# Placing the scores for maxima by a table of step lengths, in a two-layer transformer kernel

## The chip, the cores and the metric

One core of a Trainium2 chip runs the whole program. The metric is the device time of one execution in microseconds (us); lower is better.

## The reference

Input x is 16 sequences x 512 tokens x 256 features, float32. Four residual blocks follow each other, each on a layer-normalised x:

```python
x = x + attn0(_layernorm(x))   # 16 heads of 16, rotary, causal window of 128 tokens
x = x + moe(_layernorm(x))     # 8 experts, top 2: silu(x W1a) * (x W1b) @ W2, gates from a softmax
x = x + attn1(_layernorm(x))   # 16 heads of 16, xpos rotation, full causal, biases
x = x + (_layernorm(x) @ (ternary(weight) * scale).T)
# in both attentions: softmax(q k^T * scale + mask) v, then an output projection
```

## The kernel before, in words

The program has three stages: a first attention pipeline (function `pipeline`, with `routed` set), the experts, and a second attention pipeline (the same function, with `mixed` set).

A pipeline works on one sequence a turn, with the stages of several sequences overlapped. In turn i the engines finish the attention of sequence i (main steps), compute the score maxima of sequence s = i + 1, project q and k of sequence m = i + 2, and do the output projection and what follows for sequence o = i - 1. Turns run from -2 to B + 1, with B = 16. The whole order is worked out when the program is built: `turn(i)` gives each step a position between 0 and 1 within its turn, `merged` sorts them, and the resulting list `order` is walked once by every engine, which takes the instructions that are its own. A position is therefore no time. It fixes only the order in each engine's queue, and a wait holds up all that stands behind it on that engine.

The steps, by name:

- `T`: TensorE computes transposed scores of sequence i with the maximum already subtracted (L1114) and adds the mask (L991); ScalarE takes the exponential (L625). Two PSUM banks alternate. There are 28 a turn in the first pipeline (widths 256 and 128), 44 in the second (512 down to 128).
- `PV`: TensorE multiplies the exponentials with v (L1132). `sums`, `flip`, `scale`: ScalarE copies the result, TensorE transposes it back, VectorE divides by the sums.
- `S`: TensorE computes scores of sequence s (L1088), VectorE takes their row maxima (L874, L879). Two banks alternate: the score matmul of step k waits for the maximum of step k - 2. There are NS = 28 or 44 a turn, NSG = 7 or 11 for each of the 4 head groups.
- `minus`: VectorE splits the maxima into two bf16 parts (stage 0, L889 and L891); TensorE transposes them, ScalarE copies them and SyncE stores them next to q (stage 1).
- `norm`, `turn`, `project`, `rope`, `part`, `store`, `stack`: for sequence m, the layer norm on ScalarE, transposes on TensorE with a split into high (ScalarE) and low parts (VectorE, L845), projection (L986), rotation on VectorE and GpSimd, splitting into bf16 parts on GpSimd and ScalarE, and the way through DRAM into the layout of the scores. `v` and `vcopy` make v for sequence s.
- `back`, `out`, `add`, `stats2`, `aggr2`, `norm2`, `turn2`: for sequence o, the transposed attention output (L1146), the output projection (L1155), the residual and the second layer norm.
- First pipeline only: `score`, `exp2`, `gates` (20 groups of small VectorE operations), `place` route each token to two experts; `scatter` writes 8 x 128 rows a turn into the experts' input with GpSimd's indirect DMA (L505). `fetch`, `high`, `rest`, `keep` split the experts' weights into two parts, in 24 chunks through one buffer `ws`: SyncE loads one, ScalarE rounds it (L552), GpSimd subtracts (L475), SyncE stores both. A fetch waits until the chunk before it is stored.
- Second pipeline only: `gather` fetches each token's two expert outputs with GpSimd's indirect DMA (L513), `mix` adds them to x on VectorE (L717), `stats` and `aggr` start the layer norm of the next sequence, `shift` adds a bias to x on GpSimd (L540), `last` and `final` are the ternary layer.

The score step of TensorE and the indirect DMA of the scatter, before:

```python
pe.wait_ge(max_done, max(0, at - 1))                 # S: two banks, VectorE frees them
pool.wait_ge(rows_done, r + 1)                       # scatter: rows of sequence r are known
pool.indirect_dma_start(xs, ..., rn[r % 2][:, t, :], None)
```

## Time and profile before

| | |
|---|---|
| median of 3 runs | 3077.3 us (3073.93 to 3078.19) |
| the profiled execution | 3078.42 us, span 3076.7 us |
| TensorE, VectorE, ScalarE, GpSimd busy | 83%, 59%, 45%, 30% of the span |
| mean granted TensorE clock | 0.920 |
| first exponential of sequence 0, first pipeline | 102.0 us |
| first exponential of sequence 0, second pipeline | 1948.9 us |

The span runs from the first to the last instruction of the execution that was profiled. Busy time of TensorE counts matmuls whose ends are modelled, so a busy TensorE is not at its peak. The granted clock is a share of full speed, 2.4 GHz; at 0.5 the engine runs at 1.2 GHz. In the profile TensorE is PE (PEld its weight loads), VectorE is DVE, ScalarE is ACT, GpSimd is POOL and SyncE is SP. "Idle before" is an engine's idle time ahead of an instruction, with what ended it.

### The profile page before, as it was taken

How to read it: one execution, taken by the hardware profiler on the slowest of the kernel's cores; microseconds unless marked ns; L12 is line 12 of the kernel's file. 1: busy time of each engine (PE TensorE's matmuls, PEld its weight loads, DVE VectorE, ACT ScalarE, POOL GpSimd, SP SyncE). 2: the span in 40 equal slices, each digit the busy share in tenths (PEclk: the TensorE clock that was granted, in tenths of full speed). 3: DMA queues.
4: the chain of work that ended last, by engine and by line, in shares of the span. 5: the costliest groups of instructions: out<-in, count | busy, mean ns of one | idle time of the engine just before them, and what ended most of it. 6: DMA issues, size and time to landing. Idle time of an engine off the chain costs nothing. (4 is left out here: it accounts for less than half of the span.)

```text
span 3076.7 us, 51310 instructions
## 1 busy us (share of the span) xinstructions
PE 2544.8 (83%) x17745; PEld 1729.2 (56%) x17918; DVE 1829.5 (59%) x5704; ACT 1377.2 (45%) x2419; POOL 927.0 (30%) x863
## 2 busy tenths in 40 slices
PE   3788888788887849999999954788888888888887
PEld 2455555555555538888888853344545444544443
DVE  3667776667766434444444434777666766667751
ACT  2455544455454513333333311355555555555554
POOL 3444544445434210000000014433333333433300
PEclk7899989889899969999999976799999999999998
DMA  4655566555654166777777643444443333333320
GB/s 125 204 182 172 178 201 185 172 167 163 207 151 125 59 240 238 256 249 248 258 239 260 238 162 110 129 129 119 133 124 111 110 111 114 113 118 118 117 70 15
DMA packets 261846, 493.73 MB, mean 160 GB/s; under 512 B 25608, under 2 KB 192904, under 8 KB 251656
## 3 DMA queue, kind: packets, MB, share of 16 engines
q1 hardware_dynamic: 243736, 437.07, 45.2%
q0 software_dynamic: 17904, 54.02, 5.2%
q8 instruction: 117, 1.92, 0.3%
q14 instruction: 89, 0.73, 0.1%
HBM read 301.48 MB, written 188.35 MB: 159 GB/s over the span
## 5 line engine op out<-in xcount | busy, mean ns | idle before, releaser
L625 ACT ACTIVATE a_pr<-a_bank 128x512 f32<-128x512 f32 (+1 forms) x1152 | 643.6, 574 | 729.9 <-PE a_bank L991 530.4
L879 DVE CUSTOM_DVE_ANT_0 a_junk<-a_bank,a_smask 128x256 bf16<-128x256 f32 (+3 forms) x1536 | 657.3, 462 | 414.9 <-PE a_bank L1088 396.9
L1088 PE MATMUL a_bank<-a_kst,a_qst 96*128 96x256 bf16 (+3 forms) x2048 | 455.6, 296 | 179.5 <-DVE a_nmax L879 125.0
L1114 PE MATMUL a_bank<-a_qst,a_kst 98*128 98x256 bf16 (+3 forms) x2048 | 437.9, 290 | 20.3 <-ACT a_pr L625 18.9
L1088 PEld LDWEIGHTS a_bank<-a_kst,a_qst 96*128 96x128 bf16 x2048 | 166.9, 100 | 430.1 <-DVE a_nmax L879 221.9
L1132 PE MATMUL a_bank<-a_pr,a_va 128*32 128x256 f32 (+3 forms) x4096 | 356.9, 421 | 44.5 <-ACT a_pr L625 23.4
L1389 PE MATMUL e_bank<-e_xh,e_w 128*128 128x512 f32 x1248 | 391.4, 395 | 1.4 <-DVE e_xl L1370 1.4
L991 PE MATMUL a_bank<-a_mask,a_identb 128*128 128x128 bf16 (+2 forms) x979 | 286.3, 292 | 0.0
L1114 PEld LDWEIGHTS a_bank<-a_qst,a_kst 98*128 98x128 bf16 x2048 | 183.1, 101 | 137.4 <-ACT a_pr L625 62.7
L1389 PEld LDWEIGHTS e_bank<-e_xh,e_w 128*128 128x128 f32 x1248 | 229.7, 189 | 48.9 <-DVE e_xl L1370 1.8
L1389 PE MATMUL e_bank<-e_xl,e_w 128*128 128x512 f32 x624 | 246.7, 395 | 0.0
L1333 ACT ACTIVATE e_sa<-e_bank,e_b 128x512 f32<-128x512 f32 x156 | 107.5, 689 | 289.9 <-PE e_bank L1389 288.2
L1311 POOL DMA_DIRECT2D ys<-e_yt x39 | 29.5, 757 | 679.5 <-DVE e_yt L1351 662.1
L1362 DVE SCALAR_TENSOR_TENSOR e_gf<-e_bank,e_b,e_sa 128x512 f32<-128x512 f32 x156 | 117.2, 751 | 195.4 <-ACT e_sa L1333 195.4
L1403 PE MATMUL e_bank<-e_w,e_gh 128*128 128x256 f32 x1248 | 222.0, 278 | 2.9 <-DVE e_gl L1366 2.9
L505 POOL DMA_INDIRECT xs<-e_rn,e_row x128 | 126.4, 988 | 264.4 <-DMA a_kst<-a_parts_dram 160.7
L1403 PEld LDWEIGHTS e_bank<-e_w,e_gh 128*128 128x128 f32 x1248 | 193.2, 190 | 4.8 <-DVE e_gl L1366 3.4
L1132 PEld LDWEIGHTS a_bank<-a_pr,a_va 128*32 128x32 f32 x4096 | 84.2, 110 | 182.1 <-ACT a_pr L625 97.6
L1403 PE MATMUL e_bank<-e_w,e_gl 128*128 128x256 f32 x624 | 173.7, 278 | 0.0
L1366 DVE TENSOR_TENSOR e_gl<-e_gf,e_gh 128x512 fp32r<-128x512 f32 x156 | 108.0, 693 | 109.8 <-ACT e_gh L1338 109.8
L874 DVE TENSOR_REDUCE a_nmax<-a_bank 128x2 f32<-128x512 f32 (+1 forms) x192 | 130.1, 685 | 69.5 <-PE a_bank L991 69.5
L533 POOL TENSOR_TENSOR a_parts<-a_qk,a_parts 128x1024 bf16<-128x1024 f32 x64 | 139.1, 2174 | 92.2 <-ACT a_parts L600 91.9
(171 smaller groups left out, 4682.5 us busy)
## 6 DMA issues: line engine op xcount, KB each, us to landing
e_w<-ws_dram SPq DMA_DIRECT2D x39, 2048.0 KB, 9.2
a_parts_dram<-a_parts SPq DMA_DIRECT2D x224, 256.0 KB, 3.7
a_qst<-a_parts_dram SPq DMA_DIRECT2D x128, 384.0 KB, 8.2
a_kst<-a_parts_dram SPq DMA_DIRECT2D x128, 384.0 KB, 9.4
e_w<-ws_dram SPq DMA_DIRECT2D x39, 1024.0 KB, 6.0
a_parts_dram<-a_parts SPq DMA_DIRECT2D x32, 768.0 KB, 3.7
ws_dram<-a_ws SPq DMA_DIRECT2D x24, 1024.0 KB, 5.0
e_xg<-xs SPq DMA_DIRECT2D x39, 512.0 KB, 6.7
```

Of the source, the lines that this page charges most:

```text
L505: pool.indirect_dma_start(xs, bass.IndirectOffsetOnAxis(ap=row[r % 2][:, k, t:t + 1], axis=0), rn[r % 2][:, t, :], None).then_inc(scattere ...
L533: nc.gpsimd.tensor_tensor(parts[:, a, 2], qk[:, a], parts[:, a, 1], ALU.subtract)\
L625: nc.scalar.activation(pr[b][:, h:h + per, :], TB_[at % 2][:, 0:per * w].rearrange("p (h w) -> p h w", h=per), ACT.Exp, scale=scale).then_ ...
L874: last = nc.vector.tensor_reduce(nmax[:, qb, g * HG + h:g * HG + h + per], SB_[at % 2][:, 0:per * w].rearrange("p (h w) -> p h w", h=per), ...
L879: last = nc.vector.tensor_tensor_reduce(junk[:, at % 2, j * w:(j + 1) * w], SB_[at % 2][:, j * w:(j + 1) * w], smask[:, T - w:T], scale=-1 ...
L991: return nc.tensor.matmul(out, identb[:, :], rhs, start=False, stop=True, skip_group_check=True)
L1088: last = nc.tensor.matmul(out[:, j * w:(j + 1) * w], q[0:ROWS, hh, qb * P:(qb + 1) * P], k[0:ROWS, hh, k0:k0 + w], start=not whole or j == ...
L1114: nc.tensor.matmul(out[:, j * w:(j + 1) * w], k[0:AUG, hh, b * P:(b + 1) * P], q[0:AUG, hh, q0:q0 + w], start=(j == 0), stop=False, skip_g ...
L1132: last = nc.tensor.matmul(PVB[32 * j:32 * (j + 1), q0:q0 + w], va[i % 2][:, b, (g * HG + j) * VW:(g * HG + j) * VW + 32], pr[b][:, j, :], ...
L1362: nc.vector.scalar_tensor_tensor(gf[f % 2][:, :], BB[f % 2][:, :], b1[s.slot][:, FC + f:FC + f + 1], sa[f % 2][:, :], ALU.add, ALU.mult).t ...
L1389: last = nc.tensor.matmul(out[:, :], first(s.slot, low)[:, kc, col:col + P], x[s.slot][:, kc, :], start=(p == 0), stop=(p == 3 * KC - 1))
L1403: last = nc.tensor.matmul(YB[n][:, (t % 2) * D:(t % 2 + 1) * D], x[s.slot][:, f, t * P:(t + 1) * P], second(s.slot, low)[:, f, :], start=( ...
```

## The change

Positions in `turn` change, and three smaller things with them. A new function `scores_by_load` places the `S` steps of the turns from 0 on: it walks the other steps in order, adds up their lengths on TensorE and on VectorE from a table, and puts a score step behind a TensorE step wherever VectorE's share of its total has not run ahead of TensorE's share. Most other steps move a little; `gates`, `mix`, `gather`, `stats` and `shift` move more. The weight chunks get a table `CHUNKS`. A scatter waits for the exponentials that stand ahead of it in the order. The second gathers of sequence 0 write to `xn`, on semaphores of their own.

```diff
--- before.py
+++ after.py
@@ -144,11 +144,47 @@
             at += c
         return out
 
+    def tensor_cost(st):
+
+        if st[0] == "PV":
+            return 7 * p_width[st[3]] // 4
+        if st[0] == "minus":
+            return 220 * st[3]
+        return {"T": 440, "v": 2800, "turn": 440, "project": 2800, "flip": 440, "back": 440, "out": 870, "turn2": 440,
+                "last": 870, "score": 1800, "place": 350}.get(st[0], 0)
+
+    def vector_cost(st):
+
+        if st[0] == "minus":
+            return 370 * (1 - st[3])
+        return {"scale": 680, "add": 690, "stats": 420, "stats2": 420, "aggr": 380, "aggr2": 380, "turn": 690,
+                "rope": 1450, "mix": 480, "final": 750, "gates": 270}.get(st[0], 0)
+
+    def maxima_cost(n):
+
+        _, _, per, _, w = s_steps[n]
+        return 690 if per > 1 and not window else per * (100 + 5 * w // 4)
+
+    def scores_by_load(rest, s):
+
+        rest = sorted(rest, key=lambda timed: timed[0])
+        tensor_all = sum(tensor_cost(st) for _, st in rest) + 300 * NS
+        vector_all = sum(vector_cost(st) for _, st in rest) + NG * sum(maxima_cost(n) for n in range(NSG))
+        tensor, vector, k, out = 0, 0, 0, []
+        for at, st in rest:
+            tensor += tensor_cost(st)
+            vector += vector_cost(st)
+            if tensor_cost(st) and at > 0.02 and k < NS \
+                    and (vector + maxima_cost(k % NSG) / 2) * tensor_all <= tensor * vector_all:
+                out.append((at, ("S", s, k // NSG, k % NSG)))
+                tensor, vector, k = tensor + 300, vector + maxima_cost(k % NSG), k + 1
+        return out + [(0.985, ("S", s, n // NSG, n % NSG)) for n in range(k, NS)]
+
     def turn(i):
         s, m, o = i + 1, i + 2, i - 1
         out = []
         if 0 <= i < B:
-            out += [(0.05, ("minus", i, 1, 0)), (0.205, ("minus", i, 1, 1))]
+            out += [(0.05, ("minus", i, 1, 0)), (0.19, ("minus", i, 1, 1))]
             main = main_steps(i)
             out += main
             done = {st[2]: pos for pos, st in main if st[0] == "PV" and st[3] == NT - 1}
@@ -157,59 +193,64 @@
                 if g < NG - 1:
                     out += [(done[g] + 0.035, ("flip", i, g)), (done[g] + 0.055, ("scale", i, g))]
         if 0 <= o < B:
-            out += [(0.02, ("flip", o, NG - 1)), (0.04, ("scale", o, NG - 1)), (0.065, ("back", o, 0)),
-                    (0.08, ("back", o, 1)), (0.10, ("out", o, 0)), (0.12, ("out", o, 1)), (0.13, ("add", o, 0)),
-                    (0.145, ("add", o, 1))]
-            if routed:
-                out += [(0.16 + 0.02 * t, ("stats2", o, t)) for t in range(NT)] + [(0.235, ("aggr2", o))]
-            else:
-                out += [(0.155 + 0.015 * t, ("stats2", o, t)) for t in range(NT)] + [(0.21, ("aggr2", o))]
+            out += [(0.02, ("flip", o, NG - 1)), (0.04, ("scale", o, NG - 1)), (0.08, ("back", o, 0)),
+                    (0.105, ("back", o, 1)), (0.13, ("out", o, 0)), (0.15, ("out", o, 1)), (0.155, ("add", o, 0)),
+                    (0.175, ("add", o, 1))]
+            out += [(0.185 + 0.015 * t, ("stats2", o, t)) for t in range(NT)] + [(0.235, ("aggr2", o))]
             if routed:
                 out += [(0.28 + 0.02 * t, ("norm2", o, t)) for t in range(NT)]
-                out += [(0.15, ("y", o)), (0.50, ("turn2", o, 0)), (0.52, ("turn2", o, 1)), (0.58, ("score", o)),
-                        (0.66, ("exp2", o)), (0.79, ("place", o))]
-                out += [(0.615 + 0.0175 * k, ("gates", o, k)) for k in range(20)]
+                out += [(0.18, ("y", o)), (0.54, ("turn2", o, 0)), (0.56, ("turn2", o, 1)), (0.64, ("score", o)),
+                        (0.789, ("exp2", o)), (0.873, ("place", o))]
+                out += [(0.76 + 0.0112 * k, ("gates", o, k)) for k in range(20)]
             else:
-                out += [(0.235 + 0.015 * t, ("norm2", o, t)) for t in range(NT)]
-                out += [(0.31, ("turn2", o, 0)), (0.325, ("turn2", o, 1)), (0.37, ("last", o, 0)), (0.385, ("last", o, 1)),
-                        (0.40, ("final", o, 0)), (0.415, ("final", o, 1)), (0.42, ("y", o))]
+                out += [(0.255 + 0.015 * t, ("norm2", o, t)) for t in range(NT)]
+                out += [(0.355, ("turn2", o, 0)), (0.37, ("turn2", o, 1)), (0.41, ("last", o, 0)), (0.42, ("last", o, 1)),
+                        (0.435, ("final", o, 0)), (0.445, ("final", o, 1)), (0.45, ("y", o))]
         if routed and 0 <= i - 2 < B:
-            out += [(0.115 + 0.014 * k, ("scatter", i - 2, k)) for k in range(2 * NT)]
+            out += [(0.165 + 0.024 * k, ("scatter", i - 2, k)) for k in range(2 * NT)]
         if routed:
-            for j, at in ((2 * i, 0.06), (2 * i + 1, 0.40)):
-                if 0 <= j < NE * NW // WCOLS:
-                    out += [(at, ("fetch", j)), (at + 0.2, ("high", j)), (at + 0.21 + j % 2 * 0.02, ("rest", j)),
-                            (at + 0.24 + j % 2 * 0.05, ("keep", j))]
+            for j, (at_turn, at) in enumerate(CHUNKS):
+                if at_turn == i:
+                    out += [(at, ("fetch", j)), (at + 0.14, ("high", j)), (at + 0.145, ("rest", j)), (at + 0.17, ("keep", j))]
             if i == B:
                 out.append((0.03, ("pads",)))
         if 0 <= s < B:
-            lo, hi = 0.03, 0.97
-            out += [(lo + (hi - lo) * (k + 0.5) / NS, ("S", s, k // NSG, k % NSG)) for k in range(NS)]
-            out += [(0.01, ("v", s)), (0.035, ("vcopy", s, 0)), (0.055, ("vcopy", s, 1)), (0.54, ("minus", s, 0, 0)), (0.68, ("minus", s, 0, 1))]
-        for n, at in ((m, -0.5),) * (m == 0) + ((m + 1, 0.55 if routed else 0.435),) * (0 <= m + 1 < B):
-            out.append((at, ("load", n)))
+            out += [(0.01, ("v", s)), (0.035, ("vcopy", s, 0)), (0.055, ("vcopy", s, 1))]
+        for n, back in ((m, 1), (m + 1, 0)):
+            if not 0 <= n < B or n == m and m and not mixed:
+                continue
             if mixed:
+                steps = [(0.48, ("load", n)), (1.07, ("aggr", n))]
                 for t in range(NT):
-                    out += [(at - 0.165 + 0.025 * t, ("gather", n, 0, t)), (at + 0.125 + 0.02 * t, ("mix", n, 0, t)),
-                            (at + 0.135 + 0.025 * t, ("gather", n, 1, t)), (at + 0.285 + 0.02 * t, ("mix", n, 1, t)),
-                            (at + 0.365 + 0.02 * t, ("stats", n, t))]
-                out.append((at + 0.465, ("aggr", n)))
+                    first = 0.69 + 0.01 * t if n == 1 else 0.36 + 0.02 * t
+                    steps += [(first, ("gather", n, 0, t)), (0.775 + 0.03 * t, ("mix", n, 0, t)),
+                              (0.80 + 0.03 * t if n else 0.44 + 0.02 * t, ("gather", n, 1, t)), (0.92 + 0.022 * t, ("mix", n, 1, t)),
+                              (1.0 + 0.015 * t, ("stats", n, t))]
             else:
-                out += [(at + 0.25 + 0.02 * t, ("stats", n, t)) for t in range(NT)] + [(at + 0.33, ("aggr", n))]
+                steps = [(0.55, ("load", n)), (0.88, ("aggr", n))] + [(0.80 + 0.02 * t, ("stats", n, t)) for t in range(NT)]
+            out += [(at - back, st) for at, st in steps if n == 0 and back or n and int(at) == back]
         if biases and 0 <= m < B:
-            out.append((0.50, ("shift", m)))
+            out.append((0.26 if m else 0.99, ("shift", m)))
         if biases and m == 0:
             out.append((0.22, ("bias",)))
         if mixed and s == 0:
             out.append((0.0, ("quantise",)))
         if 0 <= m < B:
-            out += [(0.03 + 0.02 * t, ("norm", m, t)) for t in range(NT)]
-            out += [(0.18 if mixed else 0.20, ("turn", m, 0)), (0.195 if mixed else 0.215, ("turn", m, 1))]
+            out += [(0.12 + 0.015 * t if mixed else 0.125 + 0.015 * t, ("norm", m, t)) for t in range(NT)]
+            out += [(0.205, ("turn", m, 0)), (0.22, ("turn", m, 1))]
             for a in range(2):
-                p = 0.24 + 0.19 * a if mixed else 0.27 + 0.13 * a
+                p = 0.265 + 0.19 * a if mixed else 0.27 + 0.13 * a
                 out += [(p, ("project", m, a)), (p + 0.04, ("rope", m, a, 0)), (p + 0.065, ("rope", m, a, 1)),
                         (p + 0.15, ("part", m, a, 0)), (p + 0.21, ("part", m, a, 1)), (p + 0.27, ("store", m, a))]
-            out += [(0.70 + 0.04 * g, ("stack", m, g)) for g in range(NG - 1)] + [(1.0, ("stack", m, NG - 1))]
+            out += [(0.735 + 0.04 * g, ("stack", m, g)) for g in range(NG - 1)] + [(1.0, ("stack", m, NG - 1))]
+        if 0 <= s < B:
+            if i >= 0:
+                scores = scores_by_load(out, s)
+            else:
+                scores = [(0.03 + 0.94 * (k + 0.5) / NS, ("S", s, k // NSG, k % NSG)) for k in range(NS)]
+            half = scores[NS // 2 - 1][0] + 0.01
+            out += scores + [(max(half, 0.575 if mixed else 0.70), ("minus", s, 0, 0)),
+                             (max(half + 0.08, 0.68 if mixed else 0.78), ("minus", s, 0, 1))]
         return out
 
     order = []
@@ -218,6 +259,7 @@
     bank_use = counted([st for st in order if not (st[0] in ("turn", "out", "turn2", "last") and st[2])],
                        ("v", "turn", "project", "out", "turn2", "score", "last"))
     flip_use = counted([st for st in order if st[0] != "minus" or st[3]], ("flip", "back", "minus"))
+    exps_before = {st: sum(other[0] == "T" for other in order[:n]) for n, st in enumerate(order) if st[0] == "scatter"}
 
     ctx = ExitStack()
     with ctx:
@@ -360,6 +402,7 @@
         ws_loaded, high_done, rest_done, ws_stored = (sem(n) for n in ("ws_loaded", "high_done", "rest_done", "ws_stored"))
@@ -502,6 +545,7 @@
                         pool.wait_ge(padded, 16 * NE)
                     if r + 3 < B:
                         pool.wait_ge(stack_loaded[(r + 3) % 2][NG - 1], 32 * ((r + 3) // 2 + 1))
+                    pool.wait_ge(exp_done, exps_before[st])
                     pool.indirect_dma_start(
                         xs, bass.IndirectOffsetOnAxis(ap=row[r % 2][:, k, t:t + 1], axis=0),
                         rn[r % 2][:, t, :], None).then_inc(scattered[r % 2], 16)
@@ -509,11 +553,13 @@
                     m, k, t = st[1:]
                     if (m, k, t) == (0, 0, 0):
                         pool.wait_ge(index_loaded, 32)
-                    pool.wait_ge(mixed_in, max(0, NT * (2 * m + k - 1) + t + 1))
+                    ahead = (m, k) == (0, 1)
+                    if not ahead:
+                        pool.wait_ge(mixed_in, max(0, NT * (2 * m + k - 1) + t + 1))
                     pool.indirect_dma_start(
-                        yg[:, t, :], None, ys,
+                        (xn if ahead else yg)[:, t, :], None, ys,
                         bass.IndirectOffsetOnAxis(ap=yrow[:, k, m * NT + t:m * NT + t + 1], axis=0))\
-                        .then_inc(gathered[t], 16)
+                        .then_inc(gathered_ahead[t] if ahead else gathered[t], 16)
                 elif st[0] == "rope" and st[3] == 1:
                     m, a = st[1:3]
                     at = 2 * m + a
@@ -709,13 +755,17 @@
                     x = xt[m % RING]
                     if t == 0:
                         dve.wait_ge(x_loaded[m % RING], 16 * (m // RING + 1))
-                    dve.wait_ge(gathered[t], 16 * (2 * m + k + 1))
+                    ahead = (m, k) == (0, 1)
+                    if ahead:
+                        dve.wait_ge(gathered_ahead[t], 16)
+                    else:
+                        dve.wait_ge(gathered[t], 16 * (2 * m + k if m else 1))
                     if (m, k, t) == (0, 0, 0):
                         dve.wait_ge(index_loaded, 32)
                     if k:
                         dve.wait_ge(mixed_in, NT * 2 * m + t + 1)
                     nc.vector.scalar_tensor_tensor(
-                        x[:, t, :], yg[:, t, :], gate[:, k, m * NT + t:m * NT + t + 1], x[:, t, :],
+                        x[:, t, :], (xn if ahead else yg)[:, t, :], gate[:, k, m * NT + t:m * NT + t + 1], x[:, t, :],
                         ALU.mult, ALU.add).then_inc(mixed_in, 1)
                 elif st[0] == "stats2":
                     o, t = st[1:]
@@ -1168,6 +1218,10 @@
 WCOLS = 2 * FF
 
 
+CHUNKS = [(-1, 0.25), (-1, 0.60)] + [(i, 0.13) for i in range(B - 2)] \
+    + [(i, 0.02 + 0.18 * n) for i in (B - 2, B - 1) for n in range(4)]
+
+
 def turns_of_two(fori, step, count):
 
     step(None, Seq(None, 0))
```

## Rows read from the trace of the kernel before

**Rows 1.** Busy time and clock by turn (window; engines busy (x instructions); clock, DMA)
```profile
149.20:206.40 57.20, 50.77 (x422) 32.76 (x428) 44.27 (x198) 32.56 (x58) 21.92 (x18) 0.97 0.69 206
...
464.20:528.80 64.60, 52.69 (x421) 34.38 (x427) 44.48 (x198) 32.45 (x57) 29.73 (x26) 0.92 0.59 183
...
916.60:979.20 62.60, 52.17 (x422) 34.32 (x428) 41.66 (x190) 30.61 (x56) 23.25 (x20) 0.95 0.43 130
979.20:1029.30 50.10, 40.88 (x364) 24.73 (x368) 31.72 (x179) 24.26 (x45) 9.56 (x12) 0.93 0.22 64
1029.30:1067.70 38.40, 32.81 (x286) 18.77 (x291) 12.59 (x56) 21.61 (x42) 10.65 (x13) 0.96 0.12 42
1948.90:2012.00 63.10, 52.16 (x386) 27.87 (x391) 44.55 (x114) 33.90 (x62) 25.66 (x22) 0.93 0.43 125
2442.50:2514.20 71.70, 61.08 (x439) 34.98 (x442) 49.19 (x126) 38.47 (x72) 27.15 (x25) 0.95 0.41 119
2872.50:2942.10 69.60, 60.75 (x439) 35.22 (x442) 41.49 (x110) 38.20 (x71) 17.50 (x13) 0.95 0.34 100
```

**Rows 2.** Timeline of ScalarE in turn 6 (start, length, operation, idle before)
```profile
479.63 0.60 ACT L625 ACTIVATE a_pr<-a_bank 128x512 f32<-128x512 f32 x1 [3.06 <-PE a_bank L991]
481.05 0.59 ACT L590 CAST a_xh<-a_bank 128x512 fp32r<-128x512 f32 x1 [0.83 <-remote]
```

**Rows 3.** Timeline of TensorE, the same stretch
```profile
476.12 0.38 PE L991 MATMUL a_bank<-a_mask,a_identb 128*128 128x512 bf16 x1
```

**Rows 4.** Timeline of GpSimd, the same stretch, last of eight scatters
```profile
481.42 0.96 POOL L505 DMA_INDIRECT xs<-e_rn,e_row  x1 [0.30 <-issue]
```

**Rows 5.** Timeline of ScalarE in turn 1, the same steps
```profile
161.23 1.26 ACT L625 ACTIVATE a_pr<-a_bank 128x512 f32<-128x512 f32 x2 [0.73 <-PE a_bank L991]
```

**Rows 6.** VectorE by line and form in turn 6 (count, busy us, mean ns)
```profile
L757 DVE TENSOR_TENSOR a_ge<-a_bs 128x256 f32<-128x256 f32 x1 | 1.7, 1673 | 0.0
...
L755 DVE TENSOR_TENSOR a_gt<-a_bs 128x256 f32<-128x256 f32 x1 | 0.4, 418 | 0.0
```

**Rows 7.** Two stretches around dips of TensorE (columns as rows 1)
```profile
2490.50:2500.50 10.00, 5.20 (x26) 2.05 (x27) 8.64 (x17) 3.70 (x7) 8.53 (x6) 0.66 0.29 93
...
191.20:200.20 9.00, 7.20 (x65) 3.51 (x65) 8.86 (x45) 2.90 (x5) 1.28 (x1) 0.81 1.02 355
```

**Rows 8.** Timeline of VectorE, second pipeline, 2489.9 to 2499 us
```profile
2490.56 2.01 DVE L717 SCALAR_TENSOR_TENSOR a_xt<-a_yg,a_gate,a_xt 128x256 f32<-128x256 f32 x1
...
2493.59 2.67 DVE L717 SCALAR_TENSOR_TENSOR a_xt<-a_yg,a_gate,a_xt 128x256 f32<-128x256 f32 x1
...
2496.65 0.47 DVE L717 SCALAR_TENSOR_TENSOR a_xt<-a_yg,a_gate,a_xt 128x256 f32<-128x256 f32 x1
```

**Rows 9.** Timeline of GpSimd, the same stretch
```profile
2489.94 2.35 POOL L540 TENSOR_TENSOR a_xt<-a_xt,a_boa 128x1024 f32<-128x1024 f32 x1
...
2493.84 2.13 POOL L529 TENSOR_TENSOR a_qk<-a_qk,a_parts 128x1024 f32<-128x1024 f32 x1
2496.53 0.97 POOL L513 DMA_INDIRECT a_yg<-ys,a_yrow  x1 [0.56 <-DVE a_xt L717]
```

**Rows 10.** Waits of TensorE, turn 2442.5 to 2514.2 (us, times, longest)
```profile
PE a_bank L1088 <- DVE a_nmax L879: 4.9, 3, 2.5
PE a_bank L1146 <- ACT a_ot L641: 1.5, 1, 1.5
PE a_bank L1018 <- DVE a_rt L859: 1.3, 2, 0.7
```

**Rows 11.** Weight chunks by line (duration ns least/median/most, first and last start)
```profile
L552 ACT CAST a_ws<-a_ws x24: 1027/1052/1084, 113.4 to 830.7; 128x1024 fp32r<-128x1024 f32 x24
L475 POOL TENSOR_TENSOR a_ws<-a_ws x24: 2361/2392/2533, 114.5 to 836.9; 128x1024 fp32r<-128x1024 f32 x24
```

**Rows 12.** Landing of the 24 chunk fetches, line L407
```profile
DMA to landing us min/median/max: 3.3/8.0/13.3
```

**Rows 13.** Landing of the 24 chunk stores, line L412
```profile
DMA to landing us min/median/max: 4.3/5.0/6.6
```

**Rows 14.** Timeline of GpSimd ahead of the second pipeline's first store
```profile
1874.84 2.34 POOL L540 TENSOR_TENSOR a_xt<-a_xt,a_boa 128x1024 f32<-128x1024 f32 x1
```

1 line of the change is left out of this document (added).

## The prediction

> **What bounds the kernel now.** I read the page first: three stages, two attention pipelines with the experts between them. The change touches only the order of steps in the pipelines. I then cut the pipelines at the first exponential of each sequence and read each turn by itself. In rows 1 the reader is to see that no engine is full: a middle turn of the first pipeline takes 64.6 us with TensorE busy 52.7 and VectorE 44.5, one of the second 71.7 us with 61.1 and 49.2 [rows 1]. The 11 turns from 206.4 to 916.6 us average 64.6, the 12 from 2012.0 to 2872.5 average 71.7 [rows 1]. What is lost is TensorE's waiting, and after a wait its granted clock falls to 1.2 GHz. So I looked where it idles: three places.
>
> First, in the first pipeline, near the eight row scatters that GpSimd issues. A mask matmul begins at 476.12 [rows 3], but the exponential that needs it starts at 479.63, and the next ScalarE instruction, also released by finished matmuls, only 1.42 later [rows 2]; scatters run all that time [rows 4]. In turn 1, which has no scatters yet, this exponential and the one before it follow back to back [rows 5]. That turn takes 57.2 us, the next 64.6: the scatters cost 7.4 us a turn, whatever the mechanism. Then, still in this pipeline, the routing arithmetic ("gates") stands between maxima: a compare takes 1.67 us where its like takes 0.42 [rows 6], and TensorE idles 1.8 of 9 us in turn 1, at a mean clock of 0.81 [rows 7].
>
> Third, in the second pipeline: two mixes take 2.01 and 2.67 us, the first beside GpSimd's "shift", another takes 0.47 [rows 8, 9]. The maxima stand behind them, and the score matmuls wait 4.9 us a turn for maxima [rows 10].
>
> **The change part by part.** (a) *Scores and maxima.* They stood evenly over 0.03 to 0.97 of a turn. Working the new function through for a middle turn puts the 28 of the first pipeline between 0.032 and 0.675, 13 of them before 0.2, and the 44 of the second between 0.022 and 0.904. All gates now come after the last maximum (0.76 to 0.973). In the second pipeline the four second mixes do too; behind the four first ones (0.775 to 0.865) stand three maxima. No score matmul can then wait for a gate, and few for a mix. Worth in the first pipeline: 1.8 us idle, and 0.38 of 9 us, 3.4 us, at half clock, in which about 3.2 us of matmuls would take 1.6 [rows 7]: 3.4, I take 3.5. In the second, 10 us hold 5.2 busy at a mean clock of 0.66 [rows 7], so 6.8 us at half clock with some 3.8 of the busy time; undisturbed these matmuls need 5.2 - 1.9 = 3.3, the dip costs 6.7. I take 5.5, since exponentials pace that stretch too; bounds 2 and 6.7.
>
> (b) *Steps spread.* "back" moves to 0.08 and 0.105, "turn2" behind "rope" by 0.02 more; their waits are 1.5 and 1.3 us in the second pipeline [rows 10]. I take 2 of 2.8 there, 1 in the first; bounds 0 and all.
>
> (c) *Mixes beside gathers.* The mixes leave the tensor operations ("shift" goes from 0.50 to 0.26) and stand among the second gathers. A mix inside a gather's span took 0.47, the gather 0.97, both as usual [rows 8, 9]: cost 0. The Trainium skill (SBUF — State Buffer, section "SBUF: two separate sides") warns that GpSimd cannot write the descriptors of its DMAs while VectorE holds the shared port pair in a 2-port mode. By that rule four gathers would come up to 4 x 0.48 = 1.9 us later, 25 us over the stage and about 2945 in all; the row shows no such hold.
>
> (d) *New waits.* In the second pipeline the statistics move into the next turn (aggregate at 0.07), and ScalarE's "norm" at 0.12 waits for GpSimd's four small operations after them; queued behind it are exponentials, for which T and PV matmuls wait. Some 13 VectorE instructions stand ahead of the aggregate in the turn, at about the mix's 0.47 [rows 8] 6 us; with 2 for GpSimd, an assumption, that is 8, and 0.12 of 65 is 7.8: I take 1 us a turn, bounds 0 and 4. In the first pipeline "place" at 0.873 waits for gates 0 to 7, and ScalarE's "exp2" for gate 2: 1.2 us together, bounds 0 and 4.
>
> (e) *Scatters.* They are spread from 0.014 to 0.024 of a turn, and each waits for the exponentials ordered before it. Behind it on GpSimd stand the next scatters, the second layer norm's arithmetic, "rest" and "rope". What a held-back scatter costs no row shows. From one side nothing is left of 7.4; from the other, every TensorE completion in its stretch keeps the 1.42 us spacing (below). Spacing lets finished work drain in between, so I take half: 3.7 gained.
>
> (f) *Weight chunks.* One a turn instead of two, two in turn -1, and four each in turns 14 and 15. One buffer makes a chain: fetch 3.3, copy 1.05, subtract 2.4, store 5.0, with some 0.4 of handing on 12.2 us [rows 11 to 13]. Four at 0.18 of a turn: turn 14 took 50.1, so 9.0 apart, turn 15 took 38.4, so 6.9 [rows 1]. ScalarE stands at "high" until the fetch landed, exponentials queue behind it, SyncE at the next fetch. Three spacings each: 3 x 3.2 + 3 x 5.3 = 25.5 us, and the first fetch may land late. I take +25, bounds 5 and 38. Nothing covers it, as the last turns have little other work. Turn -1: +2.
>
> (g) *Start of the second pipeline.* The second gathers of sequence 0 go to another buffer and need not wait; "shift" (2.34 us) and the next sequence's gathers (five at 0.97) leave GpSimd's chain ahead of the first store [rows 9, 14]: 2.3 + 4.9 = 7.2. With 2 for the earlier gathers I take 9, bounds 0 and 15.
>
> **Sum.** First pipeline, per turn: 3.5 + 1 + 3.7 - 1.2 = 7.0, so 57.6 us; 12 turns with scatters give 84, turn 1 gives 3. Second: 5.5 + 2 - 1 = 6.5, so 65.2; 12 turns give 78, turns 0 and 13 about 5 each. Total: 84 + 3 + 78 + 10 + 9 - 25 - 2 = 157. The profiled execution took 3078.4 (span 3076.7), 1.1 above the median of the three runs: 3078.4 - 157 - 1.1 = 2920.
>
> **Rivals.** *The scatters' loss stays.* The gate might space them and free nothing: 12 x 3.7 = 44 less gain, 2965. For it: a scatter is no shorter than before. Against: in rows 2 the loss comes from eight in a row. By a rule of the Trainium skill (SBUF — State Buffer, "Who interferes with whom") TensorE and ScalarE wait for no other engine at the memory; then scatters could not hold up matmuls at all, moving them would give nothing, and this rival's 2965 would hold. The 57.2 against 64.6 speaks against that reading. Chance 0.14.
>
> *The dips move.* If VectorE is late for "aggr" and ScalarE stands at "norm" some 4 us, TensorE idles and falls to 1.2 GHz there: the second pipeline gains nothing, nor the first at its gates ("place"). Left: 12 x 3.5 = 42, + 9 + 3 - 27 = 27, so 3051. For it: the chain mix, gather, mix, statistics, aggregate is now short of slack. Against: VectorE is busy only 49 of 71.7. Chance 0.12.
>
> *Slower: waiting scatters stretch the slow completions.* Between 0.165 and 0.333 I count 21 TensorE completions. At 1.42 each they take 30 us, against 9.7 for that part of a 57.6 us turn: 20 us a turn. The turn is then 57.2 - 3.3 + 20 = 74, 12 x 9.4 = 113 worse; with the rest (-3 - 78 - 10 - 9 + 27) about 40 slower, 3118. It decides once the routed turn passes 70.7, a scatter cost of about 17. Against: the second pipeline's gathers are spaced, and in rows 8 work runs on beside one. Chance 0.09.
>
> *More.* With scatters free the first turn goes to 54, and the second, at 59.2 of full-clock busy time, to 61: 12 x 3.6 + 12 x 4.2 = 94 more, 2826. Chance 0.13.
>
> **Numbers.** My forecast has 0.52, with a range of its own of 2870 to 2960. Leaving out the slower case, most of the moved dips and the best of "more" gives 2840 to 3030. 0.2% is about what a measurement of this kernel can tell from no change. Slower: 0.09 and a little of the moved dips, 0.10; within it 0.03; faster 0.87.
>
> **What would show it.** Turns near 57.6 and 65.2 between first exponentials; no granted clock of 0.5 at 0.75 of a turn in the second pipeline; mixes at 0.47; compares at 0.42; scatters with gaps, and exponentials among them; turns 14 and 15 longer than 50.1 and 38.4, with ScalarE waiting for fetches. I am wrong if turns stay at 64 and 71, if a new dip stands at "norm" or "place", or if the scatters' stretch grows.

## The result: 1.9% slower, and the profile after

The changed kernel takes 3134.6 us (median of 9 runs, 3115.2 to 3146.6) against 3076.7 of the kernel before (10 runs): ratio 1.0189, 95% interval 1.0165 to 1.0212. The forecast was 2920 with a range of 2840 to 3030, and 0.10 for slower. The profiled execution took 3150.7 us, its span is 3149.1, 72.4 more than before. Of the executions below, one of e7 (3231.9 us) and two of e14 (3118.6 and 3124.8) count as slow runs and are left out of the times and ratios. Cut at the first exponential of each sequence, as in [rows 1], most of the difference lies here:

| stretch | before | after |
|---|---|---|
| first exponential of the first pipeline at | 102.0 | 109.5 |
| turns 0 and 1 | 47.3, 57.2 | 55.9, 62.1 |
| turns 2 to 13, mean | 64.40 | 64.40 |
| turns 14 and 15 | 50.1, 38.4 | 59.0, 51.5 |
| last exponential to first of the second pipeline | 881.2 | 887.7 |
| turns 1 to 12 of the second pipeline, mean | 71.71 | 73.02 |

The rest, some 7 us, lies in turns 0 and 13 to 15 of the second pipeline. The twelve turns of each mean are the steady ones and are used for every kernel below ("routed turn", "second turn"). By turn, in the columns of [rows 1]: turn 1, turn 5, turns 14 and 15, then two turns of the second pipeline.

```profile
165.40:227.50 62.10, 50.74 (x421) 32.80 (x427) 39.79 (x198) 32.10 (x56) 19.17 (x17) 0.97 0.48 145
...
422.30:487.10 64.80, 51.97 (x421) 33.51 (x427) 39.73 (x198) 32.04 (x57) 27.23 (x25) 0.95 0.50 152
...
1000.30:1059.30 59.00, 45.53 (x364) 26.52 (x368) 32.87 (x180) 28.21 (x49) 18.95 (x16) 0.83 0.47 158
1059.30:1110.80 51.50, 38.20 (x286) 21.32 (x291) 11.59 (x48) 25.71 (x46) 18.98 (x16) 0.80 0.41 146
...
2280.20:2355.40 75.20, 63.58 (x439) 36.79 (x442) 46.45 (x126) 37.59 (x72) 26.94 (x25) 0.91 0.39 112
...
2428.00:2496.40 68.40, 58.35 (x439) 34.82 (x442) 46.45 (x126) 37.40 (x72) 26.96 (x25) 1.00 0.44 124
```

VectorE has less to do in every turn (39.7 us against 44.5, 46.5 against 49.2), and the slow compares and mixes of [rows 6] and [rows 8] are gone: over the twelve turns the compare that took 1.67 us takes 0.42, and no mix takes over 0.49. TensorE's work has the same count, and the turn is no shorter. Second turns now vary from 68.4 to 75.3, with the granted clock between 1.00 and 0.91. So the waits of TensorE over twelve turns must have changed hands. The view of its waits (us in total, times, longest), first pipeline, before:

```profile
PE a_bank L986 <- DVE a_xl L845: 45.0, 12, 5.6
PE a_bank L1088 <- DVE a_nmax L879: 27.6, 38, 1.6
PE a_bank L1146 <- ACT a_ot L641: 18.5, 12, 1.5
```

The same view after; the negated maxima (a_nmt) and the exponentials (a_pr) have taken over:

```profile
PE a_bank L1164 <- DMA a_qst<-a_nmt: 46.6, 12, 4.7
PE a_bank L1182 <- ACT a_pr L671: 44.3, 36, 3.4
PE a_bank L1138 <- DVE a_nmax L929: 18.5, 28, 1.1
PE a_bank L1036 <- DVE a_xl L895: 11.5, 12, 1.5
```

Second pipeline, before:

```profile
PE a_bank L1088 <- DVE a_nmax L879: 58.8, 36, 2.5
PE a_bank L1146 <- ACT a_ot L641: 17.8, 12, 1.5
PE a_bank L1018 <- DVE a_rt L859: 16.1, 24, 0.7
PE a_bank L1088 <- DVE a_nmax L874: 13.5, 24, 0.7
PE a_bank L1114 <- ACT a_pr L625: 10.5, 24, 0.7
PE a_bank L1132 <- ACT a_pr L625: 5.2, 24, 0.2
```

and after:

```profile
PE a_bank L1164 <- ACT a_pr L671: 42.0, 42, 2.9
PE a_bank L1182 <- ACT a_pr L671: 27.7, 39, 1.4
PE a_bank L1138 <- DVE a_nmax L924: 21.7, 28, 2.1
PE a_bank L1036 <- DVE a_xt L787: 13.3, 12, 1.1
PE a_bank L1068 <- DVE a_rt L909: 10.7, 12, 0.9
```

Of the 58.8 + 13.5 = 72.3 us that score matmuls waited for maxima, 21.7 are left. But T and PV matmuls wait 42.0 + 27.7 = 69.7 us for exponentials where it was 15.7. Three places show waits that the change brought or lengthened. At the end of turn 5 SyncE issues the negated maxima behind four of the stack loads, and the first T matmul of the next sequence waits for them with nothing else in hand (timelines of SyncE and TensorE):

```profile
477.29 0.34 SPq L486 DMA_DIRECT2D a_qst<-a_parts_dram  x1
...
478.60 0.43 SPq L486 DMA_DIRECT2D a_kst<-a_parts_dram  x1
479.07 0.67 SPq L491 DMA_DIRECT2D a_qst<-a_nmt  x1
```

```profile
486.03 0.61 PE L1164 MATMUL a_bank<-a_qst,a_kst 98*128 98x256 bf16 x2 [4.73 <-DMA a_qst<-a_nmt]
```

Near the middle of that turn ScalarE stands 6.56 us at the rope's cast (in twelve turns 78.7 us, 40.0 before). GpSimd has a weight chunk's subtraction and the last scatters ahead of the rope (L568, L569), as its timeline shows below ScalarE's:

```profile
455.47 1.04 ACT L643 CAST a_parts<-a_qk 128x1024 bf16<-128x1024 f32 x1 [6.56 <-POOL a_qk L569]
```

```profile
446.86 2.38 POOL L518 TENSOR_TENSOR a_ws<-a_ws 128x1024 fp32r<-128x1024 f32 x1
...
451.96 0.96 POOL L549 DMA_INDIRECT xs<-e_rn,e_row  x1 [0.30 <-issue]
452.95 1.27 POOL L568 TENSOR_TENSOR a_qk<-a_rt 128x512 f32<-128x512 f32 x1
454.17 1.26 POOL L569 TENSOR_TENSOR a_qk<-a_rt 128x512 f32<-128x512 f32 x1
```

And at the start of the slow second turn VectorE waits at the second mixes for gathers that were issued among stack loads:

```profile
2281.53 0.48 DVE L767 SCALAR_TENSOR_TENSOR a_xt<-a_yg,a_gate,a_xt 128x256 f32<-128x256 f32 x1 [3.48 <-DMA a_yg<-ys,a_yrow]
2285.21 0.48 DVE L767 SCALAR_TENSOR_TENSOR a_xt<-a_yg,a_gate,a_xt 128x256 f32<-128x256 f32 x1 [3.19 <-DMA a_yg<-ys,a_yrow]
```

### The profile page after: what moved, and what is told of

It is laid out like the page before. It is cut to its first block and busy times, and to the rows that moved or that the text cites. A ratio compares the mean times of both kernels' runs of the same rounds, so it can differ in the third digit from the quotient of the medians.

```text
span 3149.1 us, 51327 instructions
## 1 busy us (share of the span) xinstructions
PE 2566.9 (82%) x17745; PEld 1741.3 (55%) x17918; DVE 1729.7 (55%) x5704; ACT 1374.9 (44%) x2419; POOL 922.3 (29%) x863
## 3 DMA queue, kind: packets, MB, share of 16 engines
q1 hardware_dynamic: 243736, 437.07, 44.5%
## 5 line engine op out<-in xcount | busy, mean ns | idle before, releaser
L929 DVE CUSTOM_DVE_ANT_0 a_junk<-a_bank,a_smask 128x256 bf16<-128x256 f32 (+3 forms) x1536 | 644.7, 465 | 498.9 <-PE a_bank L1138 487.3
L1164 PE MATMUL a_bank<-a_qst,a_kst 98*128 98x256 bf16 (+3 forms) x2048 | 449.9, 296 | 120.7 <-DMA a_qst<-a_nmt 62.7
L1138 PE MATMUL a_bank<-a_kst,a_qst 96*128 96x256 bf16 (+3 forms) x2048 | 464.6, 303 | 101.9 <-DVE a_nmax L929 41.6
L1182 PE MATMUL a_bank<-a_pr,a_va 128*32 128x256 f32 (+3 forms) x4096 | 364.2, 434 | 111.0 <-ACT a_pr L671 101.4
L1138 PEld LDWEIGHTS a_bank<-a_kst,a_qst 96*128 96x128 bf16 x2048 | 177.2, 104 | 345.2 <-DVE a_nmax L929 101.5
L1164 PEld LDWEIGHTS a_bank<-a_qst,a_kst 98*128 98x128 bf16 x2048 | 174.2, 101 | 278.6 <-ACT a_pr L671 105.5
L1041 PE MATMUL a_bank<-a_mask,a_identb 128*128 128x128 bf16 (+2 forms) x979 | 294.9, 301 | 0.0
```

What stands on the lines that cost most here:

```text
L929: last = nc.vector.tensor_tensor_reduce(junk[:, at % 2, j * w:(j + 1) * w], SB_[at % 2][:, j * w:(j + 1) * w], smask[:, T - w:T], scale=-1 ...
L1041: return nc.tensor.matmul(out, identb[:, :], rhs, start=False, stop=True, skip_group_check=True)
L1138: last = nc.tensor.matmul(out[:, j * w:(j + 1) * w], q[0:ROWS, hh, qb * P:(qb + 1) * P], k[0:ROWS, hh, k0:k0 + w], start=not whole or j == ...
L1164: nc.tensor.matmul(out[:, j * w:(j + 1) * w], k[0:AUG, hh, b * P:(b + 1) * P], q[0:AUG, hh, q0:q0 + w], start=(j == 0), stop=False, skip_g ...
L1182: last = nc.tensor.matmul(PVB[32 * j:32 * (j + 1), q0:q0 + w], va[i % 2][:, b, (g * HG + j) * VW:(g * HG + j) * VW + 32], pr[b][:, j, :], ...
```

## Experiments

Eighteen kernels, each timed against the kernel before in 4 to 10 executions; the ratio and its 95% interval are to that kernel. Means by turn are of the profiled execution.

**e1_early_minus.** The first half of the negated maxima back ahead of the stack loads, first pipeline.

```
-  (max(half, 0.575 if mixed else 0.70), ("minus", s, 0, 0)), (max(half + 0.08, 0.68 if mixed else 0.78), ...
+  (max(half, 0.575 if mixed else 0.54), ("minus", s, 0, 0)), (max(half + 0.08, 0.68), ...
```

> The changed kernel, with the first half of the negated maxima (minus of half 0) put back to 0.54 and 0.68 of a turn in the first pipeline; nothing else differs. Theory A (the transfer of the negated maxima now stands on SyncE's queue behind the stack loads and lands 6.9 us later, and the first T matmul of the next turn waits 4.7 us for it): the idle stretch at the end of each turn goes, and with it the half clock behind it; routed turns go from 64.7 to 58 to 60, the turn without scatters from 62.1 to about 57, fifteen turns give some 80 us, 3055. Rival B (the stack loads fill the transfer queues and the next turn waits for something else that lands with them): the wait only changes its name, turns stay within 1.5 us of 64.7, over 3110. Rival C (the scatters set the routed turn): the turn without scatters gets faster, the routed ones stay over 63.

3086.4 us, ratio 1.0022 (0.9990 to 1.0054). Routed turns 60.9 on average, most at 59.4 and two at 66.1; the wait for the transfer, which theory A named, is gone, the one behind the rope stays (3.7 us). The sizes of theory A do not hold: the mean is above its 58 to 60, the turn without scatters stays at 62.0 where it had 57, and the whole is 31 us above its 3055.

**e2_early_gathers.** First mixes and second gathers of the second pipeline back to 0.56 and 0.57.

```
-  (0.775 + 0.03 * t, ("mix", n, 0, t)), (0.80 + 0.03 * t if n else ..., ("gather", n, 1, t))
+  (0.56 + 0.02 * t, ("mix", n, 0, t)), (0.57 + 0.025 * t, ("gather", n, 1, t))     (for n > 1)
```

> The changed kernel, with the first mixes and the second gathers of the second pipeline (sequences from 2 on) back where they were before the change, 0.56 and 0.57 of a turn; second mixes, statistics and aggregate stay at 0.92 to 1.07. Theory A (the second gathers are issued into the stretch in which the stack loads keep the transfer engines full, land 9 us later, and VectorE stands 3.5 + 3.2 us at the second mixes with maxima behind): no wait at the second mixes, turns of the second pipeline from 72.3 on average to 67 to 69, 50 to 70 us off, 3065 to 3085. Rival B (what costs is the chain statistics, aggregate, GpSimd, norm across the turn's boundary): ScalarE's norm still waits, turns stay above 71, over 3115.

3120.6 us, 1.0131 (1.0109 to 1.0153). Second turns 70.3 against 73.0, no wait at the second mixes. Less than theory A asked for: the late gathers make the turns uneven, but something else holds them at 70.

**e3_old_chunks.** Two chunks a turn in turns 0 to 11, with the change's short offsets.

```
+ CHUNKS = [(j // 2, 0.06 + 0.34 * (j % 2)) for j in range(24)]
```

> The changed kernel, with the 24 weight chunks two a turn in turns 0 to 11 again (fetch at 0.06 and 0.40), none in turns -1, 14 and 15. Theory A (the four chunks each in turns 14 and 15 cost 22 us there and two in turn -1 cost 7 at the start; a second chunk in a middle turn is covered, since the turn ends at a transfer anyway): turns 14 and 15 back near 50 and 39, the first exponential near 102, middle turns within 0.5 us of 64.7; 3105. Rival B (each chunk lengthens its turn wherever it stands): turns 0 to 11 get 1 to 2 us longer, which eats half of it or more, 3118 to 3130.

3192.5 us, 1.0372 (1.0351 to 1.0393). Turns 14 and 15 are 46.8 and 39.9, but routed turns rise to 70.7. Neither theory had 6.3 us a turn. ScalarE is idle before none of the 24 copies. What grew over twelve turns is its wait at the second rope's cast, 42.9 us against 18.3, with a chunk's subtraction ahead of it on GpSimd, and TensorE's waits for exponentials, 86.3 against 44.3.

**e4_only_scores.** The kernel before, with `scores_by_load` for the scores and nothing else of the change.

```
-  out += [(lo + (hi - lo) * (k + 0.5) / NS, ("S", s, k // NSG, k % NSG)) for k in range(NS)]
+  out += scores_by_load(out, s)                                                  (after all other steps, i >= 0)
```

> The kernel before the change, with the new placement of scores and maxima by the table of lengths and nothing else (every other step, the chunks and the scatters as before). Theory A (the placement alone removes the waits of score matmuls behind gates and mixes, which I priced at 3.5 us a turn in the first pipeline and 5.5 in the second): turns 61 and 66, 2960 to 2990. Rival B (with the other steps where they were, the placement moves scores away from gates and mixes but the dips come from slow VectorE instructions beside GpSimd and stay): turns within 1.5 us of 64.6 and 71.7, 3050 to 3090. Rival C (scores placed earlier make maxima late for something else): slower than 3090.

3161.8 us, 1.0270 (1.0251 to 1.0289): routed turns 66.2, second turns 75.1. Placed by lengths, the scores alone cost 1.8 and 3.4 us a turn. Waits of TensorE over twelve second turns (to be read against the fence of before above):

```profile
PE a_bank L1171 <- ACT a_pr L664: 58.5, 48, 4.1
PE a_bank L1153 <- ACT a_pr L664: 37.8, 36, 2.4
...
PE a_bank L1127 <- DVE a_nmax L918: 13.7, 24, 0.9
```

For maxima 16.4 us (13.7, and 2.7 at the other line) instead of 72.3, for exponentials 96.3 instead of 15.7. In the second pipeline this is the finding of the study: the waits that I counted did go, and larger ones came.

**e5_two_back** is e1 and e2 together, and the base of e6, e7, e8 and e11.

> Both single edits together: the changed kernel with the first half of the negated maxima at 0.54 and 0.68 in the first pipeline, and the first mixes and second gathers of the second pipeline at 0.56 and 0.57. It is the base of the three runs beside it. If the two are independent, routed turns stay near 59.4 as with the first alone and the turns of the second pipeline near 70.2 as with the second alone: 3060 to 3070. If the profile of either depended on where the other pipeline began or on the mood of a run, over 3080.

3059.7 us, 0.9935 (0.9909 to 0.9960); 61.1 and 70.1 a turn. The two are independent.

**e6_even.** The base, scores even again.

```
-            if i >= 0:
+            if False:
                 scores = scores_by_load(out, s)
```

> The base with both edits, and the scores spread evenly over 0.03 to 0.97 of every turn again, as before the change; all other steps as changed. Theory A (the placement by lengths itself costs time, as it did alone by 3.4 and 2.4 us a turn: it takes score matmuls out of the stretches where VectorE is busy, and there TensorE waits for exponentials instead of maxima): routed turns 56 to 58, turns of the second pipeline 66 to 68, about 3000. Rival B (the placement costs only with the old places of gates and mixes; with the new ones, at the turn's end, evenly spread scores stand behind them): routed turns over 62, second pipeline over 72, over 3110. Rival C (it makes no difference either way): within 1 us a turn of the base.

2995.1 us, 0.9726 (0.9669 to 0.9783): 60.3 and 66.6. Theory A in the second pipeline; in the first even scores gain 0.9 us a turn on this base, and A's 56 to 58 is missed.

**e7_ungated.** The base, scatters where they were and without their wait.

```
-  (0.165 + 0.024 * k, ("scatter", i - 2, k))
+  (0.115 + 0.014 * k, ("scatter", i - 2, k))
-  pool.wait_ge(exp_done, exps_before[st])
```

> The base with both edits, and the eight scatters of a turn back at 0.115 to 0.213, without their wait for the exponentials. Theory A (my term of 3.7 us: eight scatters in a row hold back TensorE's completions, the wait and the spread free half of it): routed turns from 59.4 to 62 to 64, 3100 to 3120. Rival B (the late scatters and a weight chunk's subtraction stand ahead of the rope on GpSimd, ScalarE waits 6.6 us for it at about 0.54 of a turn and TensorE behind it 3.2; early scatters are out of the way): routed turns 56 to 58, 3030 to 3045. Rival C: both, and no difference.

3081.7 us, 1.0015 (0.9982 to 1.0048), 22 above the base; routed turns 62.0 against 61.1. Weakly theory A, below its 3100.

**e8_chunks_before.** The base, chunks as before the change.

```
+ CHUNKS = [(j // 2, 0.06 + 0.34 * (j % 2)) for j in range(24)]
-  (at + 0.14, ("high", j)), (at + 0.145, ("rest", j)), (at + 0.17, ("keep", j))
+  (at + 0.2, ("high", j)), (at + 0.21 + j % 2 * 0.02, ("rest", j)), (at + 0.24 + j % 2 * 0.05, ("keep", j))
```

> The base with both edits, and the weight chunks exactly as before the change: two a turn in turns 0 to 11 at 0.06 and 0.40, the copy 0.20 behind the fetch. Theory A (the lengthening by 7 us a turn with two chunks and the short offsets came from ScalarE standing at the copy; with the old offsets a second chunk costs some 1 to 2 us a turn): turns 14 and 15 near 50 and 39, the start near 102, middle turns 60 to 62, in sum 5 to 25 us faster than the base. Rival B (a second chunk costs 7 us wherever its copy stands, since its fetch, its subtraction on GpSimd and its store come into the way of stack loads and rope): turns 66 or more, 40 to 60 us slower than the base. Rival C (no cost in middle turns): 22 to 28 us faster.

3028.7 us, 0.9836 (0.9773 to 0.9900), 31 below the base. Turns 14 and 15 are 47.1 and 38.9 against 59.1 and 51.4, routed turns 60.8: nearest to rival C. So a second chunk in a middle turn need not cost; with the short offsets of e3 it did. They move copy, subtraction and store together, and e3 shows no stand at the copy, so which of the three costs there is not shown.

**e9_three_back** is e6 with the chunks of e8; **e10_scatters_earlier** is e9 with earlier scatters, still waiting.

```
-  (0.165 + 0.024 * k, ("scatter", i - 2, k))
+  (0.125 + 0.014 * k, ("scatter", i - 2, k))
```

> Evenly spread scores and the chunks as before the change, on the base with both edits; what is left of the change is the moved back, turn2, gates, place, second mixes, statistics, norm, shift and spread scatters. If the two gains add (65 by the even scores, 31 by the chunks): 2955 to 2975, routed turns 59.5 to 61, second pipeline 66 to 67.5, turns 14 and 15 near 47 and 39. If they share a cause (both hide the same waits): 2985 or more.

> The kernel of three edits back (even scores, chunks as before), with the scatters at 0.125 to 0.223 of a turn instead of 0.165 to 0.333, still behind the exponentials ordered before them. Theory A (in the routed turn the last scatters and the chunk's subtraction stand ahead of the rope on GpSimd, ScalarE waits for it near half of the turn, TensorE 2.5 to 4 us behind it and then at half clock): routed turns 1.5 to 3 us shorter than in the kernel beside it, 20 to 45 us in all. Rival B (scatters close together hold back completions): routed turns longer by 1 to 2. Rival C: within 0.5.

e9: 2967.3 us, 0.9642 (0.9626 to 0.9658), 60.1 and 66.5; the gains add. e10: 3026.4 us, 0.9830 (0.9814 to 0.9846), routed turns 64.7: rival B, and more than it said. In the turn shown the eight scatters run from 409.28 to 419.22 without a gap beyond 0.30 us. In that stretch TensorE's last matmuls start at 415.79, yet ScalarE's two casts of its finished work start at 416.70 and 419.55, and TensorE stands until 421.01 (timelines of ScalarE and TensorE):

```profile
416.70 0.58 ACT L637 CAST a_xh<-a_bank 128x512 fp32r<-128x512 f32 x1 [2.63 <-remote]
419.55 0.58 ACT L637 CAST a_xh<-a_bank 128x512 fp32r<-128x512 f32 x1 [2.27 <-remote]
```

```profile
415.79 0.43 PE L1183 MATMUL a_bank<-a_pr,a_va 128*32 128x128 f32 x8
421.01 0.76 PE L1037 MATMUL a_bank<-a_xh,a_wh 128*128 128x512 f32 x1 [4.79 <-issue]
```

In a turn of e9 the eight scatters take 18.9 us, and the same two casts start without a wait.

**e11_tensor_table.** The base, with the steps of VectorE out of the table.

```
     def vector_cost(st):
+        return 0
```

> The base with both edits, with the lengths of VectorE's own steps taken as 0 in the table, so that the scores are spaced evenly over TensorE's work alone and no longer avoid VectorE's steps. Theory A (what costs is that scores leave the stretches in which VectorE works on other things; there only T and PV are left on TensorE and each waits for an exponential): waits for exponentials fall from 11.4 us in two turns of the second pipeline to 3 to 5, turns there 66 to 67.5 as with even scores, 2995 to 3010. Rival B (any placement that departs from the even one costs, since the scores run ahead of the T matmuls): turns within 0.7 of the base's 70.0, 3050 or more.

3046.1 us, 0.9907 (0.9872 to 0.9942), second turns 69.5: rival B, though the whole is 4 us below its 3050. That the table avoids VectorE's steps is not what costs most in a second turn.

**e12_only_even.** The changed kernel with the edit of e6 and nothing else back.

> The changed kernel with evenly spread scores and nothing else back. Theory A (the placement by lengths costs 3.4 us a turn in the second pipeline; in the first the wait for the negated maxima at the turn's end covers what it costs): routed turns stay at 63.5 to 65, second pipeline at 67 to 69.5, 3080 to 3095, so about the time of the kernel before the change. Rival B (with late gathers the evenly spread scores stand behind the second mixes at the turn's end, and gain nothing): second pipeline over 71, over 3115.

2974.2 us, 0.9668 (0.9652 to 0.9684): routed turns 59.7, second turns 64.1. Both theories are far off, on the good side. The late negated maxima and the late gathers are still there and cost next to nothing in these turns; VectorE waits 11.8 us for gathers in twelve second turns, 68.9 in the changed kernel. The start still pays: the first exponential comes at 110.2, with the early maxima of e6 at 100.9. One routed and one second turn:

```profile
400.90:460.50 59.60, 51.38 (x421) 34.25 (x427) 39.73 (x198) 32.13 (x57) 27.25 (x25) 0.94 0.57 170
2442.00:2506.20 64.20, 58.53 (x439) 34.64 (x442) 44.39 (x126) 37.61 (x72) 26.99 (x25) 1.00 0.47 136
```

SyncE issues the negated maxima at 452.50, again behind four stack loads and 8 us ahead of the turn's end; but TensorE still has scores to run then, between its T and PV matmuls, and waits for the maxima 4.2 us in twelve turns, not 46.6:

```profile
PE a_bank L1164 <- DMA a_qst<-a_nmt: 4.2, 6, 1.2
```

The wait behind the rope is not covered: PV waits 4.0 us for exponentials in each of the twelve routed turns, 47.6 in all against 44.3 in the changed kernel.

```profile
PE a_bank L1182 <- ACT a_pr L671: 47.6, 12, 4.0
```

Second pipeline, twelve turns, for exponentials and maxima:

```profile
PE a_bank L1164 <- ACT a_pr L671: 19.0, 59, 0.5
PE a_bank L1138 <- DVE a_nmax L924: 14.3, 12, 1.2
PE a_bank L1182 <- ACT a_pr L671: 10.4, 47, 0.3
```

No wait is longer than 1.2 us, and the clock stays at 1.00.

**e13_even_chunks** is e12 with the chunks of e8.

> The changed kernel with evenly spread scores and the weight chunks as before the change; all other moves kept. If the chunks' 31 us (second run of them: 28) come on top of the even scores here too: 2940 to 2950, routed turns 60 to 61, second pipeline 64.1, turns 14 and 15 near 47 and 39. If a second chunk costs in the middle turns here, 2955 to 2975.

2958.3 us, 0.9623 (0.9601 to 0.9646), the fastest of all. Turns 14 and 15 are 45.0 and 38.8, but routed turns 60.9 against 59.7: about half of the gain is given back in the middle.

**e14_stretched** and **e15_even_early** separate two properties of the placement by lengths.

```
e14:  scores = [(0.04 + 0.92 * (at - first) / (last - first), st) for at, st in scores_by_load(out, s)]
e15:  scores = [(0.03 + (last - 0.03) * k / (NS - 1), ("S", ...)) ...],  last = 0.904 if mixed else 0.675
```

> The changed kernel, the placement by lengths kept in its order and proportions but stretched from its own extent (0.032 to 0.675 in the first pipeline, 0.022 to 0.904 in the second) to 0.04 to 0.96. Theory A (what costs is that the scores are used up before the turn ends, so that TensorE has nothing else to run while it waits for exponentials behind the rope and for the negated maxima): routed turns fall from 64.7 to 60 to 61.5, the second pipeline, where the extent changes little, stays within 2 us of 72.3; 3065 to 3090. Rival B (what costs is the uneven spacing itself): routed turns over 63.5, over 3115.

> The changed kernel with evenly spaced scores that end where those of the placement by lengths end: 0.03 to 0.675 in the first pipeline, 0.03 to 0.904 in the second. Theory A (the early end costs): routed turns 63.5 to 65 although the spacing is even; second pipeline between 64.1 and 68; 3030 to 3075. Rival B (the uneven spacing costs): routed turns 60 to 61, second pipeline 64 to 65, 2970 to 2990.

e14: 3089.2 us, 1.0065 (1.0035 to 1.0096), 62.3 and 70.3 a turn. e15: 3044.6 us, 0.9907 (0.9883 to 0.9931), 64.2 and 64.9. So in the first pipeline even scores with the early end give the turn of the changed kernel (64.2 against 64.4), with its wait for the negated maxima back. Being packed closer than in e12 they also wait more for maxima (0.9 us there), so the early end is not alone in it (twelve turns):

```profile
PE a_bank L1139 <- DVE a_nmax L930: 55.2, 57, 1.6
PE a_bank L1165 <- DMA a_qst<-a_nmt: 48.6, 12, 5.5
```

And e14, with a late end, keeps 62.3 against 59.7: some 2.6 us go with the uneven spacing there too. In the second pipeline the uneven spacing costs (70.3), the end hardly (64.9). The waits of e14 over twelve second turns:

```profile
PE a_bank L1140 <- DVE a_nmax L931: 41.4, 60, 1.2
PE a_bank L1166 <- ACT a_pr L673: 36.7, 72, 1.5
```

With the other lines of the two kinds, scores wait 53.7 us for maxima (19.9 in e12), T and PV 43.4 for exponentials (29.4). Against e13, whose second turns also take 64.1, twelve turns have 40 us more without a matmul and 34 more of matmul time, at a mean clock of 0.96 instead of 1.00.

**e16_chunks_new_offsets** is e12 with two chunks a turn and the short offsets.

```
+ CHUNKS = [(j // 2, 0.13 + 0.45 * (j % 2)) for j in range(24)]
```

> The changed kernel with evenly spread scores and two chunks a turn in turns 0 to 11, fetched at 0.13 and 0.58, with the change's short offsets (copy 0.14 behind the fetch, store 0.17). With the placement by lengths two such chunks made the routed turn 7 us longer. Theory A (ScalarE's stand at the copy costs only where TensorE has no scores to go on with): routed turns 60 to 62.5, 2940 to 2965. Rival B (the stand at the copy holds exponentials whatever TensorE has): routed turns over 65, over 3010.

2996.0 us, 0.9747 (0.9725 to 0.9769), routed turns 63.2. Between the two: 2.3 us more than e13, far less than e3. Here ScalarE does stand before the second copy of each turn, 54.0 us in twelve turns, for its fetch.

**e17_even_ungated** is e12 with the edit of e7.

> The changed kernel with evenly spread scores, and the scatters back at 0.115 to 0.213 without their wait. It prices my scatter term (3.7 us a turn gained by the wait and the spread) where TensorE is not bare at the turn's end. Theory A (the term holds): routed turns from 59.9 to 62.5 to 65, the turn without scatters unchanged at 57.7; 3005 to 3040. Rival B (spread and wait are worth nothing by themselves): routed turns within 0.7 of 59.9, 2965 to 2985.

3012.2 us, 0.9808 (0.9781 to 0.9835), routed turns 61.8 against 59.7. Between the theories: wait and spread are worth 2.1 us a turn, and they pay for what they gain: in twelve turns the projection's wait behind the scatters rises from 9.7 to 40.5 us without them, but PV's wait behind the rope falls from 47.6 to 6.5, since early scatters do not stand ahead of the rope.

**e18_hole** is e12 with a hole in the scores of the second pipeline.

```
+            if mixed and i >= 0:
+                scores = [(0.64 if 0.64 < at < 0.76 else at, st) for at, st in scores]
```

> The changed kernel with evenly spread scores, but in the second pipeline the five or six scores that fall between 0.64 and 0.76 of a turn are all placed at 0.64: a hole where ScalarE stands at the rope's cast. The first pipeline is as in the kernel with even scores alone. Theory A (scores are what TensorE runs on while ScalarE stands there, and the placement by lengths leaves this stretch bare): TensorE waits 2 to 4 us for exponentials near 0.74, its clock falls behind it, turns go from 64.1 to 67 to 71, 3015 to 3070. Rival B (a few scores moved by a tenth of a turn do not matter, the loss is spread over the turn): turns below 65.5, below 2995.

3015.2 us, 0.9816 (0.9789 to 0.9843), second turns 66.6. The time lies between the theories, and the wait that A named does not show: no wait for an exponential exceeds 0.5 us, the clock stays near 1.00.

```profile
PE a_bank L1166 <- ACT a_pr L673: 13.8, 44, 0.5
```

Moving these few scores by up to a tenth of a turn costs 2.5 us a turn, but not by my mechanism: against e13, twelve turns have 11 us more without a matmul and 18 more of matmul time, with no single wait that stands out. Which score in the uneven spacing of the second pipeline costs the 6 us stays open.

## Why the prediction was wrong

**The step that failed is (a), in sign.** It said that scores placed away from gates and mixes gain 3.5 and 5.5 us a turn. Against e12, which differs in this alone, they lose 64.40 - 59.73 = 4.7 and 73.02 - 64.13 = 8.9, some 163 us in 24 turns; the medians differ by 160. Without the other moves they lose 1.8 and 3.4 (e4), and with the negated maxima and gathers early 0.9 and 3.5 (e5 against e6). I priced only the waits of the score matmuls, and those fell. I did not ask what score matmuls do for others. They depend on nothing of the running sequence, so in TensorE's fixed order they are work that can run while other matmuls wait. In the first pipeline that is the wait for a transfer: with even scores the wait for the negated maxima falls from 46.6 to 4.2 us in twelve turns, and e15 brings it back; the wait for exponentials stays (44.3 and 47.6). In the second it is the wait for exponentials, 69.7 us in the changed kernel and 29.4 in e12. That uneven spacing costs there is shown (e14), and by which waits; why this spacing makes them is not.

**The gain I put down to (a) came from the other moves.** In e12 the mixes take 0.48 us and TensorE's clock stays at 1.00 in a second turn, with scores evenly among mixes. The slow mixes go with the moves, not with the scores: twelve second turns have 24 of them before and in e4 (up to 2.7 and 3.1 us), none in e12. Without (a) the terms left 3.5 us a routed turn and 1 a second turn, near 3040 in all; e12 gains 4.7 and 7.6, and 2974 was measured. Which move gave how much of the 7.6 no run isolates.

**Two moves were not priced at all.** The negated maxima went from 0.68 to 0.78, past the stack loads on SyncE's queue; e1 gets 3.5 us a routed turn back, and the first exponential from 109.5 to 102.6. The Trainium skill (DMA: Bandwidth & Descriptors, "Queues, rings and completion order") says that the transfers SyncE issues share one ring on each of the 16 engines and are consumed in ring order; the trace agrees as far as it goes, 16 KB issued at 479.07 behind four loads of 384 KB released TensorE at 486.03. The second gathers went into the stretch of the stack loads: 2.8 us a turn (e2), where (c) looked only at their time on GpSimd. That part held: 0.955 us in the median of 80, before 0.967, so no hold by VectorE shows.

**(b) right as to its waits.** "back" and "turn2" waited 17.8 + 16.1 us in twelve second turns; 2.5 + 10.7 are left, 1.7 a turn less, against 2. Whether the turn got shorter by it no run isolates, and (a) shows that a wait gone need not be time gained.

**(d) not borne out in the second pipeline, right in kind in the first.** ScalarE does not wait at "norm" (idle 0.0 before it in the twelve turns of both pipelines); VectorE waits ahead, for gathers, 68.9 us in twelve second turns. The routing's count waits for a gate 0.6 us a turn in the changed kernel and 2.1 in e12, where I had 1.2.

**(e) right in kind.** The wait of the projection behind the scatters fell from 45.0 to 11.5 us in twelve turns, 2.8 a turn; e17 gives 2.1, I had 3.7. Part of the gain goes into late scatters that stand ahead of the rope (e17), which (e) named and did not price. In e10 packed scatters cost 4.5 us a turn and ScalarE's starts are late beside them; how a scatter does that is not shown. The slower rival, that waiting scatters stretch the slow completions, did not come; slower came by (a). The rule of the Trainium skill that I set against it (SBUF — State Buffer, "Who interferes with whom") is about memory ports; here ScalarE started late on TensorE's finished work, and TensorE stood 4.79 us.

**(f) right for the end.** Turns 14 and 15 grew by 8.9 + 13.1 = 22.0, I had 25.5, taken as 25; ScalarE waits there for fetches, as foretold:

```profile
L598 ACT CAST a_ws<-a_ws 128x1024 fp32r<-128x1024 f32 x8 | 8.3, 1044 | 15.2 <-DMA a_ws<-in_we 15.2
```

In turn -1 the chunks cost 2.5 (e8, first exponential 98.8 against 101.3) to 4.4 (e13 against e12), I had 2. That one chunk instead of two relieves a middle turn was missing: 1.2 us with even scores (e13 against e12), nothing on the base (e8).

**(g) wrong in sign.** The step between the pipelines grew by 6.5 where I had -9. The first stack load comes 70.5 us after the last expert write, 72.9 before; but the next sequence's gathers now start 62.6 us after that write (30.2 before), and from the first stack load to the first exponential it takes 67.9 us, not 57.3. What on that way takes the longer no run isolates.

## What to carry to other kernels

Before moving work away from an engine that delays it, ask what it covers where it stands: independent matmuls spread evenly over a fixed order can cover waits that nobody planned, though not each of them (here the transfer's, not the one behind the rope), and the wait that they show themselves can be the cheaper one. Price a move by all queues that it passes, and test a placement alone and taken out alone: here "only this" and "all but this" (e4, e12) told in two runs what the profile of the whole change hid. Judge a second edit only on the base it will stay on: early gathers gained 2.8 us a turn with the one placement, and with the other the turn that had them was 2.4 longer (e6 against e12, which also differ in the negated maxima of the first pipeline; one mix a turn takes 2.9 us in e6).

## What the runs showed of the hardware

Beside indirect scatters 1.27 us apart ScalarE started on TensorE's finished work 2.6 and 2.3 us late (e10); with the same eight spread over 18.9 us the same two casts started at once (e9). The gathers of the kernel before landed 2.8 us after issue; in the changed kernel VectorE got the last of four 9.2 us after its issue (2276.03 to 2285.21), while stack loads ran. And waits are paid twice: over twelve second turns the changed kernel has 133.2 us without a matmul against 68.5 in e12, and its matmuls take 743.0 us instead of 701.2 at a mean granted clock of 0.94 instead of 1.00 (windows of both):

```profile
2063.00:2939.20 876.20, 743.00 (x5234) 432.87 (x5281) 557.07 (x1511) 450.41 (x842) 323.53 (x300) 0.94 0.40 117
```

```profile
1993.10:2762.70 769.60, 701.15 (x5234) 414.71 (x5282) 536.92 (x1512) 450.56 (x842) 324.20 (x300) 1.00 0.45 133
```
